# Moving a set-up, an expert order and a recurrent stage's order in a six-layer kernel

### Which function is being tuned?

```python
# 1 sliding-window self-attention, then a feed-forward layer (relu), two norms
# 2 cross-attention with ctx, window of 16:   out @ Wo.T + bo
# 3 mixture of experts: 8 experts, top 2, capacity cap
logits = xt @ wg                       # the choice of experts
disp = disp.at[idx_k.reshape(-1), loc_c.reshape(-1)].add(contrib)
h = relu(einsum('ecd,edh->ech', disp, w1) + b1[:, None, :])
out = einsum('ech,ehd->ecd', h, w2) + b2[:, None, :]
y = einsum('tk,tkd->td', gates_k * valid, out[idx_k, loc_c])
# 4 linear attention with decay:  out + alpha * (reads @ W_read.T)
# 5 recurrence over positions:
out = A + exp(u + kk) * (vv * Bm + maximum(t - 1.0, 0.0))
A = ed * A + inc * exp(kk) * vv
Bm = eg * Bm + inc * exp(-kk)
# 6 the 7 best positions of each sequence go through attention and a gelu layer
```

### What does the change do?

The fold's products and copies go from behind self-attention into its last steps. Each expert's output products follow its hidden products at once, and the fills ahead of the experts go from 10 to 4. The last eighth-group of one-hot rows is made on DVE instead of POOL. The first quad's second choice is read back by ACT's queue instead of SP's. In the recurrent stage the gates and expert sums of the last quads come earlier, the norms ln6 come ahead of the masks, ln7's norm goes into the recurrence of the next quad, and PE's turning, summing and fills are reordered.

```diff
 # PE, self-attention
+            def fold_first(i):
+                if i == NT:
+                    pe.wait_ge(s_w, 16 * N_W)
+                    pe.wait_ge(att["self"]["shifted"], NT)
+                    mm(bank[:, 3, 0:E], con_at("ones"), wg[:, :], start=True, stop=True)
+                    tr(bank[:, 3, P:2 * P], wo[:, :], ident)
+                    tr(bank[:, 3, 2 * P:3 * P], rows[:, 6], ident).then_inc(s_r["fold"], 1)
+            def fold_second():
+                pe.wait_ge(s_r["folded"], 1)
+                mm(bank[:, 3, 3 * P:3 * P + E], wo_turned, with_x[:, P:], start=True, stop=True)
+                mm(bank[:, 3, 3 * P + E:3 * P + 2 * E], bo_turned, with_x[:, P:], ...).then_inc(s_r["fold"], 1)
             def hidden_self(q):
...
+                    if q == 0 and f == 3:
+                        pe.wait_ge(s_r["folded"], 2)
...
             def weights_in(k):
                 if k == 1:
-                    pe.wait_ge(s_w, 16 * N_W)
+                    fold_second()
                     hidden_self(0)
...
-                if q == 0:
-                    pe.wait_ge(s_r["folded"], 1)
-                    mm(bank[:, 4, 3 * P:3 * P + E], wo_turned, with_x[:, P:], ...)
-                    mm(bank[:, 4, 3 * P + E:3 * P + 2 * E], bo_turned, ...).then_inc(s_r["fold"], 1)
...
-                else:
-                    pe.wait_ge(s_r["folded"], 2)
 # PE, experts
-            keep(5, 10)
+            keep(5, 4)
             turn_in(0)
-            hidden(0)
-            turn_in(1)
-            for e in range(1, E - 1):
+            for e in range(E - 1):
                 hidden(e)
-                if e >= 3:
-                    pe.wait_ge(s_moe["out"], e - 2)
-                output(e - 1, lambda j: 4 + (e - 1) % 2, e + 1)
-            pe.wait_ge(s_moe["out"], E - 3)
-            output(E - 2, lambda j: 4 + (E - 2) % 2)
+                if e >= 2:
+                    pe.wait_ge(s_moe["out"], e - 1)
+                output(e, lambda j: 4 + e % 2, e + 1)
             hidden(E - 1)
 # PE, recurrent stage
             for w in range(NQ + 2):
                 if w < NQ:
-                    ln_pe(pe, ln["ln5"], w, x_tok, fill=10 if w == 0 else 3)
+                    ln_pe(pe, ln["ln5"], w, x_tok, fill=(10, 3, 8, 3)[w])
+                if w >= 2:
+                    sums(w - 2, (3, 3, 6, 4)[w - 2])
+                if w >= NQ:
+                    spread_places(w - NQ)
                 if w == NQ + 1:
                     weights(2)
-                if w >= 2:
-                    sums(w - 2, (10, 3, 6, 2)[w - 2])
                 if w < NQ:
                     scores_values(w)
+                if 1 <= w <= NQ:
+                    ln_pe(pe, ln["ln6"], w - 1, x_tok, fill=1)
+                if w < NQ:
+                    reads(w)
                 if w in (3, 4):
                     weights(w - 3)
-                if w < NQ:
-                    reads(w)
-                if 1 <= w <= NQ:
-                    ln_pe(pe, ln["ln6"], w - 1, x_tok, fill=1)
...
+            weights(3)
+            gather_rows(2)
+            spread_places(3)
             gather_facts(2)
             gather_mask(1)
-            weights(3)
-            spread_places(3)
 # ACT
+            read_back(act, 0, 1)
...
-                    norm_act("ln5", q)
+                    if q < NQ - 1:
+                        norm_act("ln5", q)
                     ln_act(act, ln["ln5"], q)
+                if w == 2:
+                    norm_act("ln5", 3)
+                if w == 0:
+                    gate(2)
...
                 if w == 0:
-                    gate(2)
+                    gate(3)
...
-                if w == 1:
-                    gate(3)
 # DVE, one-hot rows
-                if c < 2:
+                if c != 2:
                     last = tt(rank_hot[:, r], ..., ALU.is_equal)
-                if c == 3:
-                    dve.wait_ge(s_r["rows"], 2)
-                    last = ts(rank_hot[:, r], rank_hot[:, r], 0.0, None, ALU.is_equal)
 # DVE, recurrent stage: the loop over w is written out
+            experts_sum(0); norm("ln5", 0); experts_sum(1); mask_scores(0)
+            norm("ln5", 1); add_reads(0); experts_sum(2); norm("ln6", 0); mask_scores(1); experts_sum(3)
+            norm("ln5", 2); recurrence(0); norm("ln5", 3); add_reads(1); second_told(0); norm("ln6", 1); mask_scores(2)
+            recurrence(1, lambda: norm("ln7", 0)); add_reads(2); norm("ln6", 2); second_told(1); mask_scores(3)
+            recurrence(2, lambda: norm("ln7", 1)); add_reads(3); choose(0); norm("ln6", 3); second_told(2); select(0)
+            recurrence(3, lambda: norm("ln7", 2)); choose(1); select(1); second_told(3); choose(2); select(2); norm("ln7", 3)
```

More of the change, by code:

```diff
@@ L619, in build @@
         N_W = len(LOADS) + 1
-        SHIFTS = [("ln4", 0), ("ln4", 1), ("ln4", 2), ("ln4", 3), ("ln5", 2), ("ln7", 0), ("ln5", 3), ("ln7", 1)]
+        SHIFTS = [("ln4", 0), ("ln4", 1), ("ln4", 2), ("ln4", 3), ("ln5", 2), ("ln5", 3), ("ln7", 0), ("ln7", 1), ("ln7", 2)]
         LAST_BANKS = (5, 6, 7, 4)
@@ L626, in build, with read_back @@
         CON_FIRST = sum(CONST_AT["head_of_row"])
+        def read_back(eng, q, k):
+            dst = (x_side[:, 4 * q:4 * q + 4], k_comp[:, 4 * q:4 * q + 4].rearrange("p t g s -> p t (g s)"))[k]
+            at = k * T + q * 512
+            eng.dma_start(dst, choice_rows[at:at + 512, :].rearrange("(n p) d -> p n d", p=P)).then_inc(s_quad_in[q], 16)
         @block.sync
@@ L657, in _ @@
             for q in range(NQ):
-                for k, dst in ((0, x_side[:, 4 * q:4 * q + 4]), (1, k_comp[:, 4 * q:4 * q + 4].rearrange("p t g s -> p t (g s)"))):
-                    at = k * T + q * 512
-                    sp.dma_start(dst, choice_rows[at:at + 512, :].rearrange("(n p) d -> p n d", p=P)).then_inc(s_quad_in[q], 16)
+                for k in (0, 1) if q else (0,):
+                    read_back(sp, q, k)
             for q in range(NQ):
@@ L728, in _ @@
                 rstd_of(pool, ln["ln4"], q, link)
-            pool.wait_ge(s_r["rows"], 1)
-            tt(rank_hot[:, 24:32], row_index_bf[:, None, :].to_broadcast([P, 8, P]),
-               route("row_of", TOPK * NT)[:, 24:32, None].to_broadcast([P, 8, P]), ALU.subtract).then_inc(s_r["rows"], 1)
             def fetch(e):
@@ L784, in _ @@
                     rstd_of(pool, ln["ln7"], w - 2, link)
-                if w + 1 < NQ:
+                if w == 1:
+                    add_first(3)
+                if w < 2:
                     rstd_of(pool, ln["ln5"], w + 1, link)
-                if w < 2:
-                    add_first(w + 2)
+                if w == 0:
+                    add_first(2)
+                if w == 1:
+                    rstd_of(pool, ln["ln5"], 3, link)
                 if w >= 2:
@@ L837, in turn_first @@
                 ln_pe(pe, ln["ln1"], 0, x_side, 1)
+            def fold_first(i):
[8 more added lines that the diff above has]
+                mm(bank[:, 3, 3 * P:3 * P + E], wo_turned, with_x[:, P:], start=True, stop=True)
+                mm(bank[:, 3, 3 * P + E:3 * P + 2 * E], bo_turned, with_x[:, P:], start=True, stop=True).then_inc(s_r["fold"], 1)
             def hidden_self(q):
@@ L853, in _ @@
                    lambda i: pe.wait_ge(s_q_in[i // 4], 16), lambda i: pe.wait_ge(s_quad_in[i // 4], 16),
[L854 to L858, removed]
+                   weights_in, also=fold_first, later=turn_first, fill=(8, 2, 8))
             pe.wait_ge(att["self"]["taken"], NT)
@@ L888, in _ @@
                 keys_values(q)
-                if q == 0:
-                    pe.wait_ge(s_r["folded"], 1)
-                    mm(bank[:, 4, 3 * P:3 * P + E], wo_turned, with_x[:, P:], start=True, stop=True)
-                    mm(bank[:, 4, 3 * P + E:3 * P + 2 * E], bo_turned, with_x[:, P:], start=True, stop=True).then_inc(s_r["fold"], 1)
                 if q == NQ - 1:
@@ L1172, in _ @@
                 if w < NQ:
-                    ln_pe(pe, ln["ln5"], w, x_tok, fill=10 if w == 0 else 3)
+                    ln_pe(pe, ln["ln5"], w, x_tok, fill=(10, 3, 8, 3)[w])
[3 more added lines that the diff above has]
+                    spread_places(w - NQ)
                 if w == NQ + 1:
                     weights(2)
-                if w >= 2:
-                    sums(w - 2, (10, 3, 6, 2)[w - 2])
                 if w < NQ:
                     scores_values(w)
+                if 1 <= w <= NQ:
+                    ln_pe(pe, ln["ln6"], w - 1, x_tok, fill=1)
+                if w < NQ:
+                    reads(w)
                 if w in (3, 4):
                     weights(w - 3)
-                if w < NQ:
-                    reads(w)
-                if 1 <= w <= NQ:
-                    ln_pe(pe, ln["ln6"], w - 1, x_tok, fill=1)
-                if w == 3:
-                    spread_places(0)
                 if w == NQ:
@@ L1190, in _ @@
                 if w == NQ + 1:
-                    spread_places(1)
```

(66 more changed lines are left out.)

### What does the profiler show before the change?

How to read it: one execution, slowest core, us unless ns; L and a number is a source line. 1 busy time by engine, 2 the same in 40 slices (tenths; PEclk the granted TensorE clock), 3 DMA queues, 4 the chain that set the end, 5 groups by cost and what they waited for, 6 DMA issues and landing times.

```text
span 438.0 us, 8236 instructions
## 1 busy us (share of the span) xinstructions
PE 367.1 (84%) x3228; PEld 262.8 (60%) x3228; DVE 246.9 (56%) x737; ACT 200.2 (46%) x355; POOL 190.0 (43%) x236
## 2 busy tenths in 40 slices
PE   6999987399998999998279997799777798979880
PEld 2777774376776777793136675576354474767560
DVE  1788982526999879968820100011675867656531
ACT  1676776144447867734535433320253523213640
POOL 3144547505343222024275677775142541671113
PEclk9999999589999999999669998989996888676995
DMA  8999600000000000002021112111600000001000
GB/s 275 419 408 392 203 2 1 1 1 0 2 1 0 4 1 2 1 4 72 24 54 43 36 55 54 48 55 54 183 0 0 1 0 2 24 25 48 1 1 13
DMA packets 18360, 27.54 MB, mean 63 GB/s; under 512 B 2417, under 2 KB 13682, under 8 KB 17682
## 3 DMA queue, kind: packets, MB, share of 16 engines
q1 hardware_dynamic: 16210, 22.69, 14.5%
q0 software_dynamic: 2112, 4.33, 3.4%
HBM read 20.59 MB, written 6.42 MB: 62 GB/s over the span
## 4 chain that ended last, share of the span: by engine, by line
PE 57%; DVE 13%; POOL 12%; ACT 8%; issue 6%; DMA 2%; POOLq 0%; SPq 0%; DVEq 0%; ACTq 0%
PE bank L448 8%; PE bank L425 7%; PE bank L435 7%; PE bank L591 6%; POOL choice_rows L751 4%; POOL q_diag L736 3%; PE bank L902 3%; PE bank L1037 3%; PE bank L1030 2%; PE bank L844 2%; PE bank L604 2%; POOL rstd L582 2%; PE bank L408 2%; PE bank L911 1%; DVE stats L1781 1%
## 5 line engine op out<-in xcount | busy, mean ns | idle before, releaser
L591 PE MATMUL bank<-mask_bf,ident_bf 128*128 128x512 bf16 x189 | 56.4, 438 | 3.7 <-DVE mask_bf L1531 3.3
L398 POOL TENSOR_TENSOR scratch<-k_comp,con 128x512 f32<-128x512 f32 x34 | 35.5, 1047 | 50.3 <-PE bank L425 35.8
L508 DVE TENSOR_REDUCE neg_max<-bank 128x16 f32<-128x1024 f32 x34 | 41.6, 1223 | 22.6 <-PE bank L425 22.5
L480 ACT COPY probsT<-bank 128x1024 f32<-128x1024 f32 x34 | 34.4, 1012 | 27.4 <-PE bank L435 27.3
L448 PEld LDWEIGHTS bank<-v_pair,probsT 128*64 128x64 f32 x1088 | 34.6, 138 | 15.2 <-issue 10.7
L581 POOL TENSOR_SCALAR var_e<-mv 128x4 f32<-128x4 f32 x28 | 7.4, 264 | 83.1 <-DVE mv L1784 43.8
L491 ACT ACTIVATE probs<-probs 128x1024 f32<-128x1024 f32 x34 | 35.9, 1055 | 13.2 <-DVE probs L535 13.2
L448 PE MATMUL bank<-v_pair,probsT 128*64 128x18 f32 x1088 | 37.9, 212 | 4.4 <-ACT probsT L480 4.3
L1763 DVE TENSOR_TENSOR probsT<-bank,mb 128x512 f32<-128x512 f32 x7 | 4.8, 692 | 63.7 <-PE bank L1037 63.7
L425 PE MATMUL bank<-scratch,q_diag 64*128 64x256 f32 x272 | 39.2, 407 | 0.2 <-POOL scratch L398 0.2
L435 PE MATMUL bank<-con,probs 128*128 128x128 f32 x272 | 37.2, 279 | 1.7 <-ACT probs L491 1.2
(11 more groups left out here) (296 smaller groups left out, 689.8 us busy)
## 6 DMA issues: line engine op xcount, KB each, us to landing
mw<-in_mw SPq DMA_DIRECT2D x2, 2048.0 KB, 15.8
v_pair<-in_v_self SPq DMA_DIRECT2D x4, 576.0 KB, 10.1
q_diag<-in_q_self SPq DMA_DIRECT2D x4, 512.0 KB, 9.3
choice_rows<-hT SPq DMA_DIRECT2D x1, 2048.0 KB
con<-in_const SPq DMA_DIRECT2D x1, 1249.5 KB, 16.1
k_comp<-in_k_self SPq DMA_DIRECT2D x4, 256.0 KB, 8.6
x_tok<-in_x SPq DMA_DIRECT2D x1, 1024.0 KB, 10.2
ctxT<-in_ctxT SPq DMA_DIRECT2D x1, 1024.0 KB, 9.9
```

The costliest lines, as they stand in the source:

```text
L398: mult(k_heads[:, i % 2], k_comp[:, i, :, None, :].to_broadcast([P, 2, HG, S]), hm, ALU.mult).then_inc(s["spread"], 1)
L508: have_m = link.mark(nc.vector.tensor_reduce(m, sc, AX, ALU.max, negate=True))
L591: nc.tensor.matmul(bank[:, bk, :], ident_bf[:, :], mask_bf[:, 0, None, :].to_broadcast([P, 8, S]), start=True, stop=True)
```

### How fast was the old version?

| | |
|---|---|
| time, median of 3 runs | 439.32 us (438.13 to 440.06) |
| profiled execution: its own time, and span | 439.76 us, 438.0 us |
| mean granted TensorE clock, share of full speed | 0.904 |
| PE, DVE, ACT, POOL busy | 367.1, 246.9, 200.2, 190.0 us |

### Did it help?

Run time went down by 6.7%.

| | before | after |
|---|---|---|
| time, median of 10 runs | 439.50 us (437.57 to 444.17) | 410.39 us (408.33 to 416.37) |
| ratio, 95% interval | | 0.9333 (0.9303 to 0.9364) |
| profiled execution: its own time, and span | 439.76, 438.0 us | 409.11, 407.3 us |
| mean granted TensorE clock | 0.904 | 0.947 |
| PE, DVE, ACT, POOL busy | 367.1, 246.9, 200.2, 190.0 us | 353.1, 248.7, 202.5, 191.4 us |

The account below looks back on a forecast made before the run. Three stages were said to wait on work the change moves, with POOL's indirect transfers bounding the experts and PE the projections behind the fold. 439.3 - 8 - 6 - 8 = 417.3 us; predicted 417.5 us, between 410 and 427.

Parts of the forecast that it names:

- All three stages: Fold, experts and recurrence, each said to wait on something the change moves; counted at 8, 6 and 8 us.
- one small term at the experts: Expert stage: reading back on two queues was to save about 0.5 us.
- The fold: Fold products moved ahead so PE's products run in its idle time: counted 8 us, passed on by PE-bound projections.
- That discount: Fold: taken off 11.8 us for DVE's fold delaying the first hidden layer (some 1.5 us), keys and DVE's centring; 8 us counted.
- the 11.8 us: Fold: most that could be gained, 7.5 + 1.6 us of PE's waits and 2.7 us of half-clock products.
- The experts: Expert stage, bound by POOL's indirect transfers: output(0) ahead of hidden(1) and six fewer fills start stores earlier; counted 6 us.
- The one-hot rows moved off POOL: Expert stage: moving the one-hot off POOL was to save about 0.5 us.
- The recurrent stage: Recurrence: 5 us in the first round and some 4 us in later rounds, counted as 8 us.
- the gates' term: Recurrence, first round: gates and sums ahead end PE's wait for the norm behind ACT's last gates; 5 us.
- the later rounds: Recurrence: DVE is busy 31 of 45 us there, so shorter loops can give some 4 us more.
- The tail: End of the kernel: may return part of the recurrence's gain, so 8 us was counted there.
- The strongest way to slower: Fewer fills drop the expert stage to half clock, products taking 13.2 us against POOL's 10.2: 447 us; held unlikely.

### Why was the prediction right in its direction and short in its size?

The prediction was 417.5 us, between 410 and 427, and the time was 410.4 us, at the very edge of the range. All three stages gained where it said and, but for one small term at the experts, by the mechanism that it named; two of its three terms were too small, together by 8 us.

**The main cause.** Three chains had each been held by work that stood ahead of what they needed, and each saving reached the end. With the fold's move alone the kernel took 426.2 us against 439.2, with the experts' order and fills alone 434.5 us, and with the recurrent stage's orders alone 428.3 us: 13.0, 4.7 and 10.8 us, 28.5 us together where the whole change gave 29.1, each with an interval of some 2 us to either side. Three small moves were in none of these runs: one-hot rows from POOL to DVE, one step of a norm on DVE, and one read-back on another queue.

**The fold: forecast 8 us, measured 13.0.** The prediction added up PE's two waits for the fold's copies and the extra time of the products that followed at half clock, 11.8 us, and then took off some 4 us: 1.5 us because DVE's fold would delay the last attention tile, and more because the keys and DVE's centring would limit PE. That discount is the step that failed. DVE had 6.34 us of idle time ahead of the last attention tile before and still 4.42 us after, so the fold lies in idle time; the hidden products of quad 0 even start 0.3 us earlier. For the keys of the second quad PE waited only 0.72 us. Even the 11.8 us, which it called the most that could be gained, left out the fold's own PE work behind the keys (1.0 us), which also went. The terms of the trace give 7.46 + 1.60 + 2.75 + 1.0 = 12.8 us, and both traces differ by 13.2 us at the next hidden products, 0.3 us of which were there at the first quad's hidden products already. Behind them PE was the limit, so the gain was kept.

**The experts: forecast 6 us, measured 6.2 in the traces, not in each piece.** Putting expert 0's output products ahead of expert 1's hidden products brought POOL's first store right behind its last advance fetch: 5.1 us of the stage, where 5.2 were forecast. From first to last store the stage stayed 59.9 us long, since it runs at POOL's pace. The six fills that were dropped add nothing to that: with ten fills the first store came as soon after DVE had written the experts' slots (21.5 us). The one-hot rows moved off POOL gave 0.7 us where 0.5 were forecast. Another 0.9 us, which the prediction did not have, came, by the two traces, from a small step of the norm ahead of the experts: on DVE it had stood ahead of the last logits and waited 1.24 us for POOL. The half microsecond forecast for reading back on two queues was wrong in its sign. From the last store's issue to DVE's first sum of gated expert rows (the first gated sum) it takes 6.1 us in all four traces with one queue and 6.2 to 6.7 us in the four with two. In the traces before and after, the transfer goes out 0.4 us sooner behind that store on ACT's queue, at the same moment as the first on SP's, but lands 4.2 us after its issue instead of 3.3. No run has this read-back alone.

**The recurrent stage: forecast 8 us, measured 10.8.** The prediction gave 5 us to the first round, where ACT's last gates stood ahead of the norm that PE waited for, and 4 us to the later rounds, and took 1 us off for the tail. Mis-sized is the gates' term. With the gates of the last two quads, and the additions, expert sum and norm that were moved with them, put back in the changed kernel, it took 417.3 us, and the stage from the first gated sum to the last scan became 7.7 us longer. Not only the first round grew: the distance between the first two quads' scans went from 10.5 to 17.0 us and the next from 11.3 to 14.6 us, since in PE's order every later quad's scores stand behind the delayed sums. With only the masks put back ahead of the norms the stage became 2.8 us longer in the trace (413.0 us for the kernel, whose interval overlaps that of the changed one). The tail returned nothing: 60.0 and 59.8 us. The higher clock is hardly the source: the stage ran at a granted clock of 0.85 before and 0.97 after, but with ten fills instead of four ahead of the experts it ran at 0.90 and took 58.4 us all the same. There was a cost that the prediction had not named: early additions on POOL and the last quad's sum on DVE lie ahead of the first scan, which came 20.8 us behind the first gated sum instead of 18.5, and 18.7 with the gates, additions and sum put back.

**The strongest way to slower did not come.** That way was, in the prediction, that fewer fills would let the expert stage fall to half clock. From 225 to 282 us the granted clock was 1.00 after the change. PE's products there followed each other with pauses of 0.8 to 0.9 us per expert, in which the output products wait for their hidden rows, and the clock held.

**What stays open.** The changed kernel with ten fills took 413.6 us, 3 us more than with four, although its first store came as soon. Its one trace is of a 410.9 us execution and loses 2.5 us behind the last scan, where the granted clock was 0.61 from 340 to 350 us instead of 0.85; no run shows what links this to the fills, and no trace shows the rest of the 3 us. So part of the 4.7 us of the experts' order and fills may be the fills' and not the order's. And the executions of the changed kernel themselves go from 408.3 us at a mean granted clock of 0.947 to 411.1 us at 0.939, so differences of a microsecond or two between variants can be the clock's alone.

### What carries over to other kernels?

When an engine waits, ask whether the next step needs what it waits for, or whether that only stands ahead of it in some engine's order. The output products behind the fold did not read its results, which PE first uses at 174.6 us, 100 us behind them; they waited because the fold's products stood ahead of them on PE and its parts still lay in the PSUM bank that they write. The last gates needed nothing but data whose read-back had been issued 18 us before. Before taking a discount for work that moves elsewhere, look at the idle time of the engine at its new place. And price a delay in an interleaved pipeline in every round that stands behind it in an engine's order, not only in the round where it shows.

### What did the runs show of the hardware?

POOL's one-hot rows and DVE blocked each other before. The timeline before:

```profile
207.40 1.89 POOL L731 TENSOR_TENSOR scratch<-row_index_bf,routing 128x1024 bf16<-128x1024 bf16 x1 [1.16 <-DVE routing L1696]
207.56 1.83 DVE L1701 TENSOR_SCALAR told_bf<-inside,con 128x128 bf16<-128x128 f32 x1
```

The same DVE operation after, with POOL idle:

```profile
193.51 0.30 DVE L1709 TENSOR_SCALAR told_bf<-inside,con 128x128 bf16<-128x128 f32 x1
```

It took 1.83 us beside POOL's operation and ended 0.1 us behind it, and 0.30 us alone. So moving 1.22 us of work onto DVE, in place of 0.42 us, still brought the slots forward by 0.7 us: 1.53 us less of blocking against 0.80 us more work. The Trainium skill, page "SBUF — State Buffer", section "SBUF: two separate sides", calls the port pair of DVE and GpSimd an exclusive lock that is held for a whole instruction; the trace agrees.

Before, POOL's addition for the last quad also fell beside the second scan of quad 0. That scan took 2.29 us; after the change, with POOL's addition elsewhere, it takes 1.22 us. The lines before:

```profile
330.48 1.55 POOL L761 TENSOR_TENSOR x_side<-x_side,x_tok 128x512 f32<-128x512 f32 x1 [5.10 <-ACT k_comp L1429]
```

```profile
330.81 2.29 DVE L1839 TENSOR_TENSOR_SCAN probs<-probsT,hT 128x512 f32<-128x512 f32 x1
```

After the change the two engines meet at a new place. POOL's early additions now run beside DVE's ln5 and ln6 norms:

```profile
299.85 1.26 POOL L761 TENSOR_TENSOR x_side<-x_side,x_tok 128x512 f32<-128x512 f32 x1
299.90 2.06 DVE L559 TENSOR_SCALAR x_tok<-work,mv,rstd 128x128 f32<-128x128 f32 x4 [0.91 <-POOL rstd L582]
...
305.56 1.26 POOL L761 TENSOR_TENSOR x_side<-x_side,x_tok 128x512 f32<-128x512 f32 x1
305.63 2.05 DVE L559 TENSOR_SCALAR x_tok<-work,mv,rstd 128x128 f32<-128x128 f32 x4
```

Four such norms took 1.11 us without POOL (at 293.93 us), so these two cost 0.95 us each ahead of the first scan. Together with the last quad's sum and its statistics, which now stand right ahead of that scan (1.8 us, 308.20 to 310.02), and less the 1.42 us that DVE had waited there before, this gives the 2.3 us by which the scan now lies further behind the first sum.

At the start of that stage PE also ran near half clock for a while: the granted clock was 0.60 from 295 to 299 us, and eight score products took 2.08 us at 296.11 us, against 1.16 us at 303.27. PE had stood idle for 1.11 us ahead of ten fills and 2.80 us behind them. Before the change the fills there ran without a pause until 310.9 us, the idle time behind them was 2.78 us, the granted clock stayed at 1.00 and the same eight products took 1.16 us.
